# One weight unit of expert 0: loaded later, split by GpSimd instead of ScalarE and VectorE

## The diff under test

Unit 1 of expert 0 no longer comes together with unit 0 ahead of the last rows, but behind them, in a transfer of its own; the other transfers keep their order. GpSimd makes both parts of unit 1, and TensorE's gate of that unit waits for GpSimd's semaphore. Later counts of `whi_done` and `wlo_done` are one lower from unit 2 on.

```diff
+BY_POOL = 1
-        first_in = [sem(f"first_in_{piece}") for piece in range(3)]
+        first_in = [sem(f"first_in_{u}") for u in range(IC)]
...
-                eng.wait_ge(first_in[max(0, u - 1)], 16)
+                eng.wait_ge(first_in[u], 16)
...
+        def splits_before(u):
+            return u - (u > BY_POOL)
...
-            def load_first(piece):
-                c = (slice(0, 2 * CCOLS), slice(2 * CCOLS, 3 * CCOLS), slice(3 * CCOLS, WCOLS))[piece]
-                sp.dma_start(first[:, c], wffn[0][:, c]).then_inc(first_in[piece], 16)
+            def load_first(u):
+                c = chunk_cols(u)
+                sp.dma_start(first[:, c], wffn[0][:, c]).then_inc(first_in[u], 16)
...
                 if part == 0:
                     load_first(0)
-            load_first(1)
-            load_first(2)
+            for u in range(1, IC):
+                load_first(u)
...
             assert built[0] == CONSTS
+            weights_arrived(pool, BY_POOL)
+            pool.tensor_copy(whi[0][:, chunk_cols(BY_POOL)], packed(BY_POOL)).then_inc(pool_hi, 1)
+            pool.wait_ge(pool_hi, 1)
+            pool.tensor_tensor(wlo[0][:, chunk_cols(BY_POOL)], packed(BY_POOL),
+                               whi[0][:, chunk_cols(BY_POOL)].bitcast(F32), ALU.subtract).then_inc(pool_lo, 1)
...
-            for u in range(2):
-                split_hi(u)
+            split_hi(0)
...
-            for u in range(2):
-                split_lo(u)
+            split_lo(0)
...
             def gate(s):
                 u, t = STEPS[s]
-                pe.wait_ge(whi_done, u + 1)
-                pe.wait_ge(wlo_done, u + 1)
+                if u == BY_POOL:
+                    pe.wait_ge(pool_lo, 1)
+                else:
+                    pe.wait_ge(whi_done, splits_before(u) + 1)
+                    pe.wait_ge(wlo_done, splits_before(u) + 1)
```

More of the change, by code:

```diff
@@ L211, in build @@
         sw_done, hid_done, hhi_done, hlo_done = sem("sw_done"), sem("hid_done"), sem("hhi_done"), sem("hlo_done")
+        pool_hi, pool_lo = sem("pool_hi"), sem("pool_lo")
         whi_done, wlo_done, down_done = sem("whi_done"), sem("wlo_done"), sem("down_done")
@@ L313, in load_expert @@
                 else:
-                    sp.wait_ge(whi_done, IC * (e - TSLOTS + 1))
-                    sp.wait_ge(wlo_done, IC * (e - TSLOTS + 1))
+                    sp.wait_ge(whi_done, splits_before(IC * (e - TSLOTS + 1)))
+                    sp.wait_ge(wlo_done, splits_before(IC * (e - TSLOTS + 1)))
                 load_ring(item, wffn[e], part)
@@ L659, in split_lo @@
             def split_lo(u):
-                dve.wait_ge(whi_done, u + 1)
+                dve.wait_ge(whi_done, splits_before(u) + 1)
                 dve.tensor_tensor(wlo[u // IC % 2][:, chunk_cols(u)], packed(u),
```

## The computation

```python
k = concat([ctx, xn @ wk.T]); v = concat([ctx, xn @ wv.T])
x = x + softmax((xn @ wq.T) @ k.T / 16) @ v @ wo.T        # xn = layernorm(x)
h = layernorm(x)
for e in range(8):
    y = (silu(h @ gate_w[e].T) * (h @ up_w[e].T)) @ down_w[e].T
    out = out + y * w[:, e:e + 1]                         # w: top-p weights
x = x + out
```

## Where the time went without the edit

| what | value |
|---|---|
| time, median of 3 runs | 200.88 us (200.41 to 200.92) |
| the profiled execution: its time, its span | 200.79 us, 199.0 us |
| busy TensorE, VectorE, ScalarE, GpSimd | 98%, 67%, 47%, 1% of the span |
| granted TensorE clock, mean | 0.997 |
| moved per second by DMA, slices from 65 to 80 us | 407, 414, 416 GB/s, then 263 GB/s in the last with transfers of weights |

### Profiler output for the unedited kernel

One profiled execution on the slowest core, in us unless ns is written; L12 is line 12 of the kernel. 1 busy time (PEld: TensorE's weight loads), 2 busy tenths in 40 slices (PEclk: granted clock), 3 DMA queues, 4 the chain that ended last, 5 costly groups with the idle time before them and its releaser, 6 DMA issues.

```text
span 199.0 us, 3339 instructions
## 1 busy us (share of the span) xinstructions
PE 194.6 (98%) x1194; PEld 161.0 (81%) x1194; DVE 133.8 (67%) x297; ACT 92.6 (47%) x194; POOL 1.7 (1%) x11
## 2 busy tenths in 40 slices
PE   8999999999999999999999999999999999999993
PEld 7846846546556759999999999999999999999993
DVE  0577352346548687696878867887877878878743
ACT  2315546306306675494545534535436345364440
POOL 3000000000000000000000000000000000000000
PEclk9999999999999999999999999999999999999998
DMA  6999999999999999601888692069189860000003
GB/s 230 380 415 409 403 406 407 408 407 410 404 409 415 407 414 416 263 0 7 27 237 134 173 185 12 3 246 112 8 282 77 27 27 0 0 3 0 0 3 92
DMA packets 11312, 41.09 MB, mean 206 GB/s; under 512 B 1376, under 2 KB 2592, under 8 KB 11296
## 3 DMA queue, kind: packets, MB, share of 16 engines
q1 hardware_dynamic: 11168, 40.76, 66.1%
q10 hardware_dynamic: 128, 0.11, 0.2%
HBM read 39.03 MB, written 0.46 MB: 198 GB/s over the span
## 4 chain that ended last, share of the span: by engine, by line
PE 86%; DMA 8%; SPq 3%; DVE 1%; issue 0%; POOL 0%; POOLq 0%
PE scores L946 30%; PE ptb L984 18%; PE ob L946 8%; DMA rows<-ctx_n 8%; PE scores L1082 8%; PE ob L1059 6%; SPq L298 2%; PE tail L854 2%; PE ptb L846 2%; PE mb L864 1%; PE mb L1045 1%; PE ob L911 1%; PE ptb L875 1%; DVE rows L839 1%; PE mb L911 1%; PE ob L901 1%
## 5 line engine op out<-in xcount | busy, mean ns | idle before, releaser
L490 ACT CAST hhi<-rows 128x448 fp32r<-128x448 f32 (+1 forms) x33 | 18.3, 555 | 49.9 <-DVE rows L771 48.0
L776 DVE TENSOR_TENSOR hlo<-rows,hhi 128x448 fp32r<-128x448 f32 (+1 forms) x33 | 20.1, 611 | 16.5 <-ACT hhi L490 16.2
L946 PE MATMUL scores<-x2hi,whi 128*128 128x448 f32 (+1 forms) x114 | 29.6, 341 | 0.0
L946 PE MATMUL scores<-x2hi,wlo 128*128 128x448 f32 (+1 forms) x114 | 29.3, 338 | 0.0
L946 PE MATMUL scores<-x2lo,whi 128*128 128x448 f32 (+1 forms) x114 | 29.2, 337 | 0.0
L662 DVE TENSOR_TENSOR wlo<-ring,whi 128x768 fp32r<-128x768 f32 x28 | 26.8, 958 | 2.2
L403 ACT CAST whi<-ring 128x768 fp32r<-128x768 f32 x28 | 23.2, 830 | 0.0
L1059 PE MATMUL ob<-rows,probsT 125*56 125x256 f32 x192 | 22.0, 381 | 0.2 <-DMA rows<-ctx_n 0.2
L984 PE MATMUL ptb<-hhi,whi 128*128 128x448 f32 x60 | 21.8, 363 | 0.0
L984 PE MATMUL ptb<-hhi,wlo 128*128 128x448 f32 x60 | 21.7, 362 | 0.0
L984 PE MATMUL ptb<-hlo,whi 128*128 128x448 f32 x60 | 21.6, 360 | 0.0
(11 more groups left out here) (207 smaller groups left out, 256.6 us busy)
## 6 DMA issues: line engine op xcount, KB each, us to landing
rows<-ctx_n SPq DMA_DIRECT2D x24, 512.0 KB, 12.7
ring<-ctx_t SPq DMA_DIRECT2D x24, 500.0 KB, 8.2
ring<-wffn SPq DMA_DIRECT2D x14, 768.0 KB, 12.5
rows<-w32T SPq DMA_DIRECT2D x6, 224.0 KB, 11.2
front<-xw SPq DMA_DIRECT2D x1, 768.0 KB, 4.4
first<-wffn SPq DMA_DIRECT2D x1, 768.0 KB, 15.6
first<-wffn SPq DMA_DIRECT2D x2, 384.0 KB, 15.7
wkv<-wproj SPq DMA_DIRECT2D x1, 512.0 KB, 10.3
```

The lines of the kernel that those rows point to most:

```text
L490: act.copy(hhi[u % 2][:, t], hid[u % 2][:, t]).then_inc(hhi_done, 1)
L776: dve.tensor_tensor(hlo[u % 2][:, t], hid[u % 2][:, t], hhi[u % 2][:, t].bitcast(F32), ALU.subtract).then_inc(hlo_done, 1)
L946: ins = mm(dst, w[k], xx[:, k, t], start=n == 0, stop=n == 3 * KD - 1)
```

## Measured

The kernel now needs 0.72% more time.

The changed kernel takes 202.36 us (median of 5 runs, 201.76 to 202.5), against 200.9 us before (5 runs, 200.41 to 201.04): a ratio of 1.0072, 95% interval 1.0052 to 1.0092. It is 1.46 us slower. The profiled execution took 202.46 us with a span of 200.7 us.

The account below looks back on a forecast made before the run. The prediction took two engines to bound the kernel: transfers back to back up to 71.8 us, then dense TensorE work fed by ScalarE and VectorE chains. Its sum was 200.9 − 0.1 + 1.2 = 202.0 us, range 200.5 to 202.9.

Parts of the forecast that it names:

- 0.1 us of gain: TensorE's wait for the last rows, which land about 0.95 us earlier: 0 to 0.2 us back, 0.1 us in the sum.
- 1.2 us of loss: At the output projection, TensorE delayed because GpSimd's subtraction holds VectorE's: 1.2 us in the likeliest case's sum.
- TensorE standing about 1.3 us: At the output projection, if VectorE's subtractions are held: about 1.3 us, with no idle time later to regain it.
- the wait for the last rows: TensorE's wait of 0.2 us before the change, the most that the earlier landing of those rows could give back.
- The step that failed: GpSimd's subtraction holds VectorE's two subtractions from 73.7 to about 75.2 us, on a chain without slack before the output projection.
- GpSimd's copy was costed too high: GpSimd's split of unit 1: 1.7 us for the copy, at least as much for the subtraction, 71.9 to 75.4 us or later.
- VectorE had been given 0.96 us: One subtraction of about 0.96 us taken off VectorE by the change; little of that was expected to count.
- The doubt: Whether GpSimd holds VectorE through a shared port pair: somewhat likelier than not; if the engines don't disturb each other, 200.7 us.

## Looking back

### Why the prediction was right in direction and size, and where it was wrong

The main cause, shown by two runs: GpSimd's cast and subtraction (0.82 and 1.82 us, from 72.00 to 74.73 us) hold VectorE's operations that take two operands from SBUF. With just such a copy and subtraction added beside the kernel before, the time was 202.4 us, as that of the changed kernel (202.36 us); with constants written in their place it was 201.08 us, and with the changed order of transfers alone 201.11 us, against 200.81 us.

- Forecast was 202.0 us, as 0.1 us of gain and 1.2 us of loss, though the working had TensorE standing about 1.3 us. Measured was 202.36 us. The loss is the term that came out larger: TensorE stood 1.35 us for the normalized tokens and 0.16 us for their low part, 1.51 us together.
- The gain had been put at 0 to 0.2 us. Counted from the last pair's first weighted sum, TensorE was done with the weighted sums after 7.25 us, against 7.55 us: 0.30 us less, as the two last ran in one piece, without the wait for the last rows. That the change brought this isn't shown: with GpSimd's two instructions added to the kernel before, the order of transfers unchanged, that wait was absent too. Then TensorE stood 1.35 us, and from the tokens' transposition to the output projection it took 2.52 us instead of 2.25 us, with the 0.16 us of standing for the low part in it. So −0.30 + 1.35 + 0.27 = 1.32 us, the difference between 11.12 and 9.80 us from the weighted sum to the projection. Units 2 and 3 land where they did, so ScalarE starts to scale the attention output at 74.54 us, against 74.52 us.
- The profiled execution is 1.66 us late at the projection. The 0.34 us beyond these 1.32 us were there before the last pair's weighted sum, behind a wait of TensorE near 23 us; no term of the forecast stood for them, and their cause stays open.
- The step that failed: the prediction let GpSimd's subtraction hold VectorE's subtractions for units 2 and 3, from 73.7 to 75.2 us, with TensorE standing at the output projection. What was held were two operations of the layernorm, on 112x1 elements, ahead of them: 0.71 us instead of 0.16 us, and 1.88 us instead of 0.22 us. The subtractions themselves took 1.82 us for both, against 1.93 us before; they began 1.82 us later because the layernorm did. And TensorE stood earlier in its order, at the transposition of the normalized tokens. That the size came out near the forecast is in part luck: another operation was held, at another place, for about as long: 1.66 us beyond its own 0.22 us, against the 1.5 us of the forecast.
- GpSimd's copy was costed too high, the subtraction was not: 1.7 us for the copy and at least as much for the subtraction, from a select over 128 columns. They took 0.82 and 1.82 us. So the subtraction started earlier, at 72.91 us, and met the layernorm. Its result was there at 74.73 us, 4 us before the gate of unit 1.
- VectorE had been given 0.96 us by the change, and used part of it: it reached the layernorm 0.52 us earlier, counted from TensorE's weighted sum. So the 2.21 us of hold (0.55 and 1.66 us) made the tokens 1.69 us later. In the kernel before they were ready 0.68 us before TensorE came (73.57 and 74.25 us), and TensorE now came 0.3 us earlier, counted from the same weighted sum: 1.69 − 0.68 + 0.3 = 1.31 us, close to the 1.35 us that it stood.
- The doubt was whether the two engines disturb each other at all; no row before showed them at work together. The Trainium skill, "SBUF — State Buffer", section "Who interferes with whom", states that a VectorE instruction with two inputs in SBUF contends with a GpSimd instruction that reads SBUF and not with one that only writes it, and that the loser blocks for the whole instruction. The traces agree on these points: the operation of 0.22 us took 1.88 us beside GpSimd's subtraction and ended with it, at 74.76 and 74.73 us, and took 0.22 us beside GpSimd's writing of constants.

The same split by GpSimd, with unit 1 loaded ahead of the last rows, took 200.92 us: it held VectorE's split of unit 0 (1.73 us instead of 0.96 us), which had time.

### What to carry to other kernels

Before work goes to an idle GpSimd, look at what VectorE does in that window, and ask of each operation whether it takes two operands from SBUF; a chain of small dependent ones that TensorE waits for is the worst neighbour, since one of 0.2 us lasts as long as GpSimd's instruction. When such work must go there, choose the window, by the order of the loads that release it, so that what is held has slack. And price a hold by the first held operation on the path, not by the longest one in the window.

### What the runs showed of the hardware that had not been expected

- A small operation is held as a large one is: one of 112x1 elements, 0.22 us alone, took 1.88 us beside GpSimd's subtraction, and a split of 128x768, 0.96 us alone, took 1.73 us.
- The recorded starts don't tell who wins. The operation of 1.88 us is recorded from 72.88 us, 0.03 us ahead of GpSimd's subtraction at 72.91 us, and it was VectorE's that stood; GpSimd's took 1.82 or 1.83 us in each of the three runs that had it, whatever VectorE did.
- Two VectorE operations with one operand in PSUM and one in SBUF ran beside GpSimd's reading instructions, with unit 1 loaded early, and neither was held: 0.39 and 0.38 us for 128x224 elements, as without them. Three with a single operand, on 112x1 elements, ran beside GpSimd's copy when it was added to the kernel before: 0.15, 0.15 and 0.14 us, as without it.
